# X hats spread over rows by DMA through memory instead of by matmul, and a hint on TensorE's attention branch

**Profiler page.** The page is one execution under the profiler, slowest core; times in us unless marked ns, Lnnn a source line. Parts: engine busy times, 40 slices in busy tenths (PEclk is TensorE's granted clock), DMA queues, the critical chain, the costliest instruction groups (busy, mean ns, idle before and its releaser), DMA issues.

```text
span 264.1 us, 4933 instructions
## 1 busy us (share of the span) xinstructions
PE 211.4 (80%) x1632; PEld 96.2 (36%) x1632; DVE 165.8 (63%) x298; ACT 131.6 (50%) x266; POOL 90.1 (34%) x97
## 2 busy tenths in 40 slices
PE   3599889699898989898999636295989899967740
PEld 1243345345454535454544202123524332322310
DVE  4545468679797978888898557042395861355250
ACT  2605577575776768585853373143203634235410
POOL 7500588279495959495870020000000000000000
PEclk9997799979999999999999985566865955976595
DMA  7052100101201010100000000000000000000010
GB/s 251 6 128 80 35 20 27 38 9 27 65 16 45 2 44 4 38 9 0 2 0 2 1 1 18 5 1 25 0 0 0 0 0 0 0 0 13 0 62 9
DMA packets 4530, 6.50 MB, mean 25 GB/s; under 512 B 974, under 2 KB 3696, under 8 KB 4501
## 3 DMA queue, kind: packets, MB, share of 16 engines
q1 hardware_dynamic: 3893, 5.32, 6.5%
q10 hardware_dynamic: 608, 0.82, 1.0%
HBM read 4.03 MB, written 0.82 MB: 18 GB/s over the span
## 4 chain that ended last, share of the span: by engine, by line
PE 66%; DVE 11%; issue 7%; ACT 7%; DVEq 3%; DMA 3%; SPq 0%; ACTq 0%
PE EX L669 14%; PE HY L656 11%; PE EX L645 5%; PE EX L818 4%; PE EX L608 3%; DVE WT L1205 3%; PE EX L635 3%; PE HY L831 3%; PE HY L889 2%; PE HY L883 2%; PE HY L575 2%; PE EX L621 2%; PE HY L839 2%; PE HY L797 2%; PE EX L883 1%
## 5 line engine op out<-in xcount | busy, mean ns | idle before, releaser
L1205 DVE TENSOR_TENSOR WT<-HY,HX 110x520 f32<-110x520 f32 (+2 forms) x144 | 82.4, 623 | 21.3 <-PE HY L656 16.3
L669 PE MATMUL EX<-WT,ZT 110*32 110x260 f32 (+3 forms) x576 | 45.8, 364 | 0.4 <-DVE WT L1205 0.4
L997 ACT ACTIVATE HX<-EX 110x400 f32<-110x400 f32 x72 | 35.8, 497 | 16.8 <-PE EX L645 14.6
L656 PE MATMUL HY<-YP,const_f 128*110 128x260 f16 (+3 forms) x288 | 41.2, 266 | 0.3 <-DVE WT L1205 0.3
L399 POOL TENSOR_TENSOR XQ<-CH,MK 64x400 f16<-64x400 f32 x23 | 23.7, 1032 | 41.4 <-ACT CH L970 40.4
L656 PEld LDWEIGHTS HY<-YP,const_f 128*110 128x110 f16 x288 | 31.3, 130 | 13.3 <-issue 10.8
L401 POOL TENSOR_TENSOR CH<-CH,MK 64x400 f32<-64x400 f32 x23 | 25.6, 1115 | 1.8
L645 PE MATMUL EX<-XQ,const_f 128*110 128x400 f16 x72 | 24.5, 341 | 0.5 <-ACT HX L997 0.3
L403 POOL TENSOR_TENSOR XQ<-CH,XQ 64x400 f16<-64x400 f32 x23 | 23.5, 1020 | 1.8
L1095 ACT ACTIVATE PT<-EX 100x800 f32<-100x800 f32 x16 | 12.5, 834 | 14.3 <-PE EX L821 14.3
L635 PE MATMUL EX<-WH,XI 128*110 128x288 f16 x32 | 10.9, 342 | 7.9 <-ACT CH L965 7.2
(11 more groups left out here) (185 smaller groups left out, 280.2 us busy)
## 6 DMA issues: line engine op xcount, KB each, us to landing
MK<-mask_scratch SPq DMA_DIRECT2D x7, 281.2 KB
XI<-XPHL SPq DMA_DIRECT2D x12, 60.5 KB, 2.2
const_f<-in_const_f SPq DMA_DIRECT2D x1, 640.5 KB, 5.4
X<-in_x SPq DMA_DIRECT2D x2, 200.0 KB, 3.7
mask_scratch<-MSK SPq DMA_DIRECT2D x2, 200.0 KB, 2.0
out<-H SPq DMA_DIRECT2D x2, 200.0 KB, 2.0
W<-in_w_conv ACTq DMA_DIRECT2D x1, 288.0 KB, 4.3
const_f<-in_const_f ACTq DMA_DIRECT2D x1, 274.0 KB, 3.5
```

Of the source, the lines that this page charges most:

```text
L656: last = nc.tensor.matmul(HY[0:PIX, 2 * pair + bank, at:at + rows * WW], sel_y[:, at_sel:at_sel + PIX], YP[m % 2][:, g, lo * WW:(lo + rows ...
L669: last = nc.tensor.matmul(acc[O * j:O * (j + 1), lo * WW:(lo + rows) * WW], ZT[m % 2][:, j, O * t:O * (t + 1)], WT[k % 3][:, bank, at:at + ...
L997: nc.scalar.activation(HX[t % XAHEAD][:, :], hxp[0:PIX, 0:HW], ACT.Copy).then_inc(s.hx_done, 1)
L1205: last = nc.vector.tensor_tensor(WT[k % 3][:, :, at:at + rows * WW], HY[0:PIX, 2 * pair:2 * pair + 2, at:at + rows * WW], windows(HX[t % X ...
```

**Old kernel.**

| | before |
|---|---|
| median of 3 runs | 266.73 us (264.69 to 270.56) |
| profiled execution | 265.95 us, span 264.1 us |
| PE busy | 211.4 us, 80% |
| DVE busy | 165.8 us, 63% |
| ACT busy | 131.6 us, 50% |
| POOL busy | 90.1 us, 34% |
| mean granted TensorE clock | 0.848 |
| moved by DMA | 6.50 MB |

**Computes.**

```python
# x: [8, 32, 20, 20], normalised over channels
om = conv3x3(x, w_off) + b_off                     # 27 channels
o1, o2, m = split(om, 3); mask = sigmoid(m)
py, px = dy + base_y, dx + base_x                  # [8, 9 taps, 20, 20]
sampled = bilinear_gather(x, py, px) * mask        # [8, 32, 9, 20, 20], zero outside
out = einsum('bckhw,ock->bohw', sampled, w_dcn) + b_dcn
x = x + silu(batchnorm(out))
# then, on the tokens t of x, for p in 33 steps:
op = argmax(h[0, 0, :19])
h = attention(h, p, op) if am[op] else h
h = ffn(h, p, op) if fm[op] else h
```

**Change tried.** The matmul that spreads the x hats, its PSUM bank, ScalarE's copy to HX, the fp16 split of the x hats and the constant sel_x go. The masked x hats stay in fp32 in CH, which now has two buffers. SyncE writes them to a scratch tensor in memory, once for three taps, and reads each tap's back with a broadcast over the 5 rows into one of five HX buffers. All y lows run on GpSimd. The pixels lose their padding columns, so a tile has 100 partitions instead of 110, and the first convolution takes cut windows. The pixels' products have a PSUM bank of their own. The mask loads, argument copies and mask store are issued between the x hats. TensorE's branch in front of the attention gets a hint whose place is the start of the batch norm.

```diff
-        CH = sb("CH", [128, NG, HW])
+        CH = [sb(f"CH{p}", [128, NG, HW]) for p in range(2)]
...
-        def x_parts(eng, run, m, g, first=False):
+        def masked(eng, run, m, g, first=False):
...
-            rows, lows = slice(64, 128), slice(0, 64)
-            eng.tensor_tensor(XQ[m % 2][rows, g, :], CH[rows, g, :], MK[m % 2][rows, g, :], ALU.mult).then_inc(s.hi_x, 1)
-            eng.wait_ge(s.hi_x, n)
-            eng.tensor_tensor(CH[rows, g, :], CH[rows, g, :], MK[m % 2][rows, g, :], ALU.mult).then_inc(s.hat_x, 1)
-            eng.wait_ge(s.hat_x, n)
-            eng.tensor_tensor(XQ[m % 2][lows, g, :], CH[rows, g, :], XQ[m % 2][rows, g, :], ALU.subtract).then_inc(s.lo_x, 1)
+            eng.wait_ge(s.hat_y, run.image(m, NG, g + 1))
+            rows = slice(64, 64 + GT * WW)
+            x = CH[m % 2][rows, g, :]
+            eng.tensor_tensor(x, x, MK[m % 2][rows, g, :], ALU.mult).then_inc(s.hat_x, 1)
...
+            def x_hats(run, m, k):
+
+                g, i = divmod(k, GT)
+                n = run.tap(m, k)
+                if i == 0:
+                    sp.wait_ge(x_out[g], 16 * run.image(m, 1, 1))
+                wait(sp, s.w_done, units_through(n - HXN))
+                sp.dma_start(HX[n % HXN][:, :], hat_dram[m % 2, g, WW * i:WW * (i + 1)].unsqueeze(0).to_broadcast([YT_ROWS, WW, HW])).then_inc(hx_in[n % HXN], 16)
+
+            def x_hats_out(run, m, g):
+
+                sp.wait_ge(s.hat_x, run.image(m, NG, g + 1))
+                sp.dma_start(hat_dram[m % 2, g], CH[m % 2][64:64 + GT * WW, g, :]).then_inc(x_out[g], 16)
+
+            def spreads(run, first=0, after=lambda m, k: None):
+
+                for m in range(B):
+                    for k in range(first if m == 0 else 0, TAPS):
+                        x_hats(run, m, k)
+                        after(m, k)
+                        if m + 1 < B and k in (6, 8):
+                            x_hats_out(run, m + 1, (6, 8).index(k))
+                        if m and k == 1:
+                            x_hats_out(run, m, 2)
...
+            arguments(0, (2, 3))
+            near = Run(NEAR)
+            x_hats_out(near, 0, 0)
+            for k in range(GT):
+                x_hats(near, 0, k)
+            x_hats_out(near, 0, 1)
             sp.wait_ge(s.msk_out, 16)
...
-            def spread_x(run, m, t):
-
-                g, i = divmod(t, GT)
-                if i == 0:
-                    pe.wait_ge(s.lo_x, run.image(m, NG, g + 1))
-                wait(pe, s.hx_done, run.tap(m, t))
-                nc.tensor.matmul(hxp[0:PIX, 0:HW], sel_x[:, PIX * i:PIX * (i + 1)], XQ[m % 2][:, g, :], start=True, stop=True).then_inc(s.repx_done, 1)
...
             def rest():
+                ahead = pe.mark_branch_hint_location()
                 batch_norm()
...
-                steps(pe, counters, attention, ffn, lambda n: token_row(hxp), pe.nop)
+                steps(pe, counters, attention, ffn, lambda n: token_row(pZ), pe.nop, ahead)
...
-            def hat_x_out(run, m, t):
-                act.wait_ge(s.repx_done, run.tap(m, t, 1))
-                before = run.tap_beside(m, t, 1 - XAHEAD)
-                if before:
-                    wait(act, s.w_done, run.unit(before[0], before[1] * run.kind.per_tap))
-                nc.scalar.activation(HX[t % XAHEAD][:, :], hxp[0:PIX, 0:HW], ACT.Copy).then_inc(s.hx_done, 1)
...
                     if q == 0:
-                        dve.wait_ge(s.hx_done, run.tap(m, t, 1))
+                        n = run.tap(m, t)
+                        dve.wait_ge(hx_in[n % HXN], 16 * (n // HXN + 1))
...
-                        if m + 1 < B:
-                            for g in LOW_TAPS:
-                                if t == LOW_TAPS[g]:
-                                    y_lows(dve, run, m + 1, g)
```

More of the change, by code:

```diff
@@ L15 @@
+import itertools
 from contextlib import ExitStack
@@ L31 @@
 NHALF = B // BQ
-PADW, PADR = WW + 2, HH + 2
-PADN = PADW * PADR
 NT = 4
 YT_ROWS = HH // NT
-PIX = YT_ROWS * PADW
+PIX = YT_ROWS * WW
 PARTS = 4
@@ L52 @@
 RELU_A, RELU_V = ((0, 1, 2), (0, 1)), ((3,), (2, 3))
-XAHEAD = 3
+HXN = 5
 SCALE = float(1.0 / np.sqrt(C))
@@ L99, in shape_constants @@
             for x in range(WW):
-                p = r * PADW + 1 + x
-                sx[i * WW + x, i, p] = sx[64 + i * WW + x, i, p] = 1.0 / HAT
+                p = r * WW + x
                 for j in range(NT):
@@ L167, in tap_beside, with units_through @@
         return divmod(n, TAPS) if 0 <= n < B * TAPS else None
+def units_through(tap):
+    near = B * TAPS
+    return tap + 1 if tap < near else near + FULL.per_tap * (tap + 1 - near)
+NEAR, FULL = Pass(True), Pass(False)
 def metaformer_program(nc, ins, out):
@@ L183, in metaformer_program @@
         mask_dram = nc.dram_tensor("mask_scratch", [NHALF, 128, HW], FP32).ap()
+        hat_dram = nc.dram_tensor("hat_scratch", [2, NG, GT * WW, HW], FP32).ap()
         const_f32 = sb("const_f32", [128, sum(F32_COLS.values())])
@@ L196, in metaformer_program @@
         chan_mean, chan_spread, batch_mean, ident, tile_sum, diag_mask = (columns(const_f32, F32_COLS, n) for n in F32_COLS)
-        sel_arg, sel_x, sel_y, pos_w, pos = (columns(const_f16, F16_COLS, n) for n in F16_COLS)
+        sel_arg, sel_y, pos_w, pos = (columns(const_f16, F16_COLS, n) for n in F16_COLS)
         ramp = sb("ramp", [1, OPS * STEPS])
@@ L219, in metaformer_program @@
         RS = sb("RS", [128, NHALF, QC])
-        XPHL = sb("XPHL", [128, 2, NHALF, PADR, PADW], FP16)
-        XI = sb("XI", [128, B, PADR, PADW], FP16)
+        XPHL = sb("XPHL", [128, 2, NHALF, HH, WW], FP16)
+        XI = sb("XI", [128, B, HH, WW], FP16)
         OMF = sb("OMF", [128, NHALF, HW])
@@ L232, in metaformer_program @@
         FAR = sb("FAR", [1, 8], I32)
-        CH = sb("CH", [128, NG, HW])
+        CH = [sb(f"CH{p}", [128, NG, HW]) for p in range(2)]
         MK = [sb(f"MK{p}", [128, NG, HW]) for p in range(2)]
         YP = [sb(f"YP{p}", [128, NG, HW], FP16) for p in range(2)]
-        XQ = [sb(f"XQ{p}", [128, NG, HW], FP16) for p in range(2)]
         ZT = [sb(f"ZT{p}", [PIX, NT, TAPS * O]) for p in range(2)]
-        HX = [sb(f"HX{p}", [PIX, HW]) for p in range(XAHEAD)]
+        HX = [sb(f"HX{p}", [PIX, HW]) for p in range(HXN)]
         WT = [sb(f"WT{p}", [PIX, 2, 512]) for p in range(3)]
@@ L281, in metaformer_program @@
         EX = pb("EX", [128, 4, 512])
-        hxp, acc, pA, pB = (EX[:, i] for i in range(4))
+        pZ, acc, pA, pB = (EX[:, i] for i in range(4))
         names = """x_in0 x_in1 ln_const_in w_in conv_const_in step_const_in zeroed
@@ L300, in metaformer_program @@
         ARG_TAPS, HAT_TAPS, HIGH_TAPS = (0, 2, 4), (1, 3, 5), (2, 4, 6)
-        PIXEL_TAPS, LOW_TAPS = (1, 3, 5, 6), {0: 4, 2: 8}
+        PIXEL_TAPS = (1, 3, 5, 6)
         SUM_TAP, U_TAP = 3, 5
-        NEAR, FULL = Pass(True), Pass(False)
         mask_in = (s.mask_in0, s.mask_in1)
+        hx_in = (s.hx0, s.hx1, s.hx2, s.hx3, s.hx4)
+        x_out = (s.xw0, s.xw1, s.xw2)
         def wait(eng, done, count):
@@ L343, in registers, with either, steps @@
             return [eng.alloc_register(f"{name}_{r}") for r in ("far", "live", "na", "nf")]
-        def steps(eng, counters, attention, ffn, no_ffn, finish):
+        names_of = itertools.count()
+        def either(eng, value, then, otherwise, hint=None):
+            n = next(names_of)
+            zero, nonzero, done = (f"{part}_{n}" for part in ("zero", "nonzero", "done"))
+            branch = eng.br_eq(value, 0, on_true=zero, on_false=nonzero)
+            if hint is not None:
+                branch.branch_hint(hint)
+            with nc.body(nonzero, valid_engines=[eng.engine]):
+                then()
+                eng.br(done)
+            with nc.body(zero, valid_engines=[eng.engine]):
+                otherwise()
+                eng.br(done)
+            nc.switch_bb(done)
+        def steps(eng, counters, attention, ffn, no_ffn, finish, hint=None):
             live, na, nf = counters
@@ L355, in step, with attend @@
                 key = eng.snap(live, min_val=0, max_val=KEYS * 65)
-                with eng.If(key & 1):
+                def attend():
                     attention(eng.snap(na, min_val=0, max_val=STEPS))
                     eng.reg_add(na, na, 1)
-                with eng.Else():
-                    eng.nop()
+                either(eng, key & 1, attend, eng.nop, hint)
                 with eng.If(key & 2):
@@ L378, in y_lows @@
         def y_lows(eng, run, m, g):
[L380 to L388, removed]
-        def x_parts(eng, run, m, g, first=False):
+            eng.wait_ge(s.hi_y, run.image(m, NG, g + 1))
+            eng.tensor_tensor(YP[m % 2][64:128, g, :], CH[m % 2][0:64, g, :], YP[m % 2][0:64, g, :], ALU.subtract).then_inc(s.lo_y, 1)
+        def masked(eng, run, m, g, first=False):
             if first:
@@ L463, in _, with beside @@
             masks_out(0)
-            sp.wait_ge(s.msk_out, 16)
[L465 to L470, removed]
```

(109 more changed lines are left out.)

22 lines of the change are left out of this document (5 added, 17 removed).

**Estimate beforehand.** VectorE was to bound the taps at 11.7 us an image instead of TensorE at 14.0. Middle images save 11.5 us, images 0 and 1 2.5 and 3.5, the start loses 2.5: together -15 us, 252 us, range 246 to 260.

**Effect.** Slower: a run takes 5.3% more time than it did.

The changed kernel takes 280.37 us (median of 4 runs, 277.69 to 281.95) against 265.71 us before (264.53 to 270.56): a ratio of 1.053, 95% interval 1.041 to 1.066. It is slower by 5%. The forecast was 252 us, with a range of 246 to 260.

What follows compares the result with a forecast made beforehand.

Steps and rivals of the forecast that it cites:

- That TensorE sets the pace before, with VectorE behind it: Middle image of the taps: 14.0 us, TensorE busy 12.97, VectorE 12.10; afterwards TensorE 10.9, VectorE the limit at 11.2.
- the images were to save 17.5: Taps: five middle images save 11.5 us, images 0 and 1 save 2.5 and 3.5 us, the last hardly gains.
- VectorE's price: Taps on VectorE: two multiplications a tap at 0.623 us, 11.2 us an image, 11.7 us expected with semaphore round trips.
- That the new transfers keep up: DMA in the taps: SyncE issues an image's 13 in 8.5 us; five buffers lead by about 5 us over 2.2 us landing.
- That nothing but the taps' work sets TensorE's speed: TensorE in the taps: unstated assumption; a middle image takes 14.0 - 3.1 = 10.9 us, at the durations of before.
- That the start loses 2.5 us: Start: two transfers in a row, 2.2 us each, replace two elementwise operations, a matmul and a copy; about 2.5 us lost.
- That the hint brings little: Branch before the attention: little gain, since VectorE's wait for the attention's weights already covers a late jump.
- The strongest way to the other side: Taps at the transfers' pace of 1.7 us, 122 us in all, kernel near 273 us; slower had a chance of 0.04.

**Why the prediction was wrong.**

- **That TensorE sets the pace before, with VectorE behind it, and that taking off the x spread (24.5 us) and VectorE's y lows (13.8 us) would leave VectorE as the limit.** That mechanism was right: with the change's transfers laid out so that they spread over more DMA engines, VectorE was busy 15.97 of 16.90 us in a stretch at full clock. That this kernel took 251.8 us, the very figure of the forecast, is luck. Its taps took 110.0 us against 116.0 before, 6.0 us less where the images were to save 17.5; the lower clock still took some 17 us of them. The part behind the taps, where nothing was forecast, was 8.6 us shorter; the hint alone is worth 5.5 us. VectorE's price was also too high: 144 multiplications of 0.623 us overlap to 82.4 us busy, and at full clock 15 taps went in 16.90 us, 10.1 us an image and not 11.7.

- **That the new transfers keep up, since SyncE can issue 13 in 8.5 us and a transfer lands in 2.2 us.** This is the step that failed, and the main cause of the slowdown. Issues cost 0.71 us, close to the 0.65 us assumed; five buffers are there. Neither asks how many DMA engines work on a transfer. The read of a tap's x hats has the 5-fold broadcast as its outer dimension, the mask load the 3 taps: all through the taps the DMA engines' share stood at 0.33 to 0.34, near 5/16, at 117 GB/s, with five packets under way at once as the commonest number. The write of the hats took 4.7 us to land instead of 2.2 us, and VectorE waited 21.8 us for x hats. An estimate from the packets: 7,200 of 0.073 us for the reads, five at a time, are 106 us, and seven mask loads of 60 packets of 0.185 us, three at a time, are 26 us; if the same engines carry both, that is 132 of the 139 us from the first read to the end of the taps. So the transfers alone can set the pace of the changed kernel. With the same 18.91 MB in the same queue, an outer dimension of 20 in the reads alone took 14.6 us off, the mask load in three pieces alone 11.9 us, and both together 28.6 us, from 280.4 to 251.8 us. So the slowdown comes from transfers of which few packets run at once. The Trainium skill (DMA: Bandwidth & Descriptors, section "Rules for kernel authors") warns that a leading broadcast of c copies confines a DMA to at most c engines; the shares, the packets under way and the three kernels agree with it.

- **That nothing but the taps' work sets TensorE's speed.** The prediction carried the durations of before, nearly all at 2.4 GHz in the taps (mean clock 0.98 between 45 and 140 us), over to a kernel with waits. In the changed kernel waits of TensorE of 2.2 to 3.6 us, behind late transfers, were followed by stretches of 14 to 20 us at 1.2 GHz, in which a tap took 2.0 us and TensorE was busy without a gap (13.50 of 13.50 us). Between 45 and 150 us the lower level took some 55 us, by the mean clock of 0.74, and 17 us with both layouts mended. With a filler matmul for each tap, 31.9 us more of TensorE's time made the kernel 23.6 us longer, so TensorE has little to spare at that clock. But in the three slow stretches of the changed kernel the DMA queue was never idle for more than 1% of the time either, so how much of the 28.6 us the lower clock costs by itself stays open. That late transfers bring it fits the waits ahead of the stretches and the fall from 55 to 17 us; one wait of 3.33 us put into the kernel before brought only 3.5 us of it.

- **That the start loses 2.5 us to two transfers in a row.** It did not: VectorE's first multiplication began at 30.04 us, against 31.27 us before. Presumably the dropped fp16 split of the x hats paid for the two transfers; no run shows it alone. The late reads came after the third tap.

- **That the hint brings little, because the attention waits for its weights anyway.** The attention does wait, but the 2.8 us were won elsewhere: in front of the first feed-forward TensorE had waited 5.92 us for nothing that the profile shows, and with the hint alone it waited 3.17 us, for VectorE. The hint alone, with the branch rewritten to take it, made the kernel before 5.5 us faster (0.969, 0.957 to 0.982). The hint is in the changed kernel too, so the x hats' route costs more than the 14.7 us that it is slower by: in the profiled executions its taps end 17.4 us later, and the part behind them is 3.2 us shorter.

- **The strongest way to the other side was the right one:** transfers that take longer than a tap, 273 us. It named the right mechanism, transfers that set the pace, at 1.7 us a tap; in the changed kernel 134.7 us passed from the first multiplication of the 72 taps to the end of the last, 1.9 us each. It was given a chance of 0.04 and taken for a limit of the queue and not of the layout. The row that it needed, a rate that a broadcast load reaches, was not looked for; the mask loads of the kernel before, with their 3 by 20 rows, were such a load: 60 packets of 0.185 us, three at a time, are 3.7 us for 281 KB, 78 GB/s (an estimate from its packets).

**What to carry to other kernels.**

When a matmul broadcast is replaced by a DMA, work out the transfer's time from the engines it can spread over, not from issue and landing alone: write the outer dimension of both sides down, and put the long one outermost. A DMA share that stands flat at a simple fraction (here 0.34, near 5/16) while an engine waits for data can be a ceiling of the layout and not of the memory; here a change of layout lifted it. And look at the clock behind a wait of TensorE as well as at its length. Last, a total that comes out as forecast proves little: compare it stage by stage.

**What the runs showed of the hardware that was not expected.**

- The same wait had two outcomes. In the kernel before, one wait of TensorE of 3.33 us halved the clock for about 3.5 us and cost 3.9 us in all (by medians, within noise); in the changed kernel one of 3.62 us was followed by 20 us at half clock, on a TensorE busy 19.73 of 20.00 us. The changed kernel has a short case too: behind a wait of 2.11 us at 46.0 us the clock was 0.54 for 2 us, 0.80 over the next 4 and 1.00 after that. What makes the stretch long stays open.
- More work did not bring the clock back: with a matmul of 32 rows of zeros more in every tap, the clock was 0.50 in two windows of 15 us running that TensorE filled wholly, and its mean in the execution fell from 0.761 to 0.717.
- A hint on the branch in front of the attention shortened a wait in front of the feed-forward that runs before it, by 2.8 us. The page of that kernel lists 17 packets for one queue of instructions, where the kernel before has 14; but the changed kernel, with the same hint, lists 15, so they do not tell what the hint does.
